# Second half of a Strassen-like product with a LoRA weight: T3's adding gathers issued before the DMAs that make T4

## What was changed

GpSimd's program for the second half is the only thing that differs: the two adding gathers of T3 are issued before the two DMAs that make T4. All waits stay with their transfers. T3's halves wait for the low parts of units 1 and 3 of product 3; T4's halves wait for the low parts of product 2 and for T2's halves to have landed.

```diff
             for half in range(2):
                 gather_after(1, "T2", half, 1, 5)
             for half in range(2):
+                gather_after(1, "T3", half, 1, 3)
+            for half in range(2):
                 make_t4(1, half)
-            for half in range(2):
-                gather_after(1, "T3", half, 1, 3)
```

## The program it belongs to

```python
# step 1: linear layer with the sequence's own weight, plus residual
w = weight[adapter_ids]
x = x + jnp.einsum('bsi,boi->bso', x, w)
# step 2: masked mean over the last axis, convolution of 5 taps over rows, gate, plus residual
mask = (jnp.arange(T)[None, :] < length[:, None]).astype(x.dtype)
y = jnp.einsum('bet,bt->be', x, mask) / length[:, None]
yc = lax.conv_general_dilated(y[:, None, :], conv_w, ...)[:, 0, :]
x = x + x * jax.nn.sigmoid(yc)[:, :, None]
```

## Where the time went without the edit

| | |
|---|---|
| time, median of 3 runs | 206.66 us (206.29 to 208.07) |
| the profiled execution | 206.62 us |
| its span on the slowest core (core 3) | 204.8 us; all cores 196.3 to 204.8 us |
| TensorE busy | 177.8 us (87%) |
| VectorE busy | 140.3 us (68%) |
| ScalarE busy | 88.5 us (43%) |
| GpSimd busy | 62.0 us (30%) |
| read from HBM, written | 29.36 MB, 4.19 MB |
| chain that ended last | DMA 39%, TensorE 36%, VectorE 9% |

### Its profile

One profiled execution on the slowest core, in us unless ns is written; L12 is line 12 of the kernel. 1 busy time (PEld: TensorE's weight loads), 2 busy tenths in 40 slices (PEclk: granted clock), 3 DMA queues, 4 the chain that ended last, 5 costly groups with the idle time before them and its releaser, 6 DMA issues.

```text
span 204.8 us, 2503 instructions; the slowest of 8 cores (196.3 to 204.8 us)
## 1 busy us (share of the span) xinstructions
PE 177.8 (87%) x746; PEld 142.1 (69%) x746; DVE 140.3 (68%) x204; ACT 88.5 (43%) x99; POOL 62.0 (30%) x47
## 2 busy tenths in 40 slices
PE   5989999258676998899999999999999438989992
PEld 4868878146455886588888888888888326778871
DVE  0219394396999845999999985594748446899171
ACT  2236390053258524658316354445435131705171
POOL 4870363000319992921410540223081000000000
PEclk9999999957999999999999999999999955999999
DMA  2999999992280089999999998069999940002877
GB/s 50 212 265 328 297 261 275 334 341 100 26 181 0 3 154 213 222 201 211 351 310 339 283 203 181 3 109 192 206 214 210 208 96 0 0 3 97 262 228 233
DMA packets 8252, 37.90 MB, mean 185 GB/s; under 512 B 1328, under 2 KB 1584, under 8 KB 5680
## 3 DMA queue, kind: packets, MB, share of 16 engines
q0 software_dynamic: 5152, 29.36, 59.9%
q1 hardware_dynamic: 3088, 8.39, 13.3%
HBM read 29.36 MB, written 4.19 MB: 164 GB/s over the span
## 4 chain that ended last, share of the span: by engine, by line
DMA 39%; PE 36%; DVE 9%; issue 7%; POOL 5%; ACT 1%; DVEq 1%; POOLq 0%; SPq 0%; ACTq 0%
PE psum L924 34%; DMA wblk<-weight,piece_at 22%; DMA xs<-x 10%; DMA x<-weight,unit_at 6%; DVE ring_lo L623 3%; POOL wblk L351 2%; DVE xs L610 2%; POOL x L351 1%; DMA adapter_i<-adapter 1%; POOL wblk L360 1%; DVE xs L641 1%; PE psum L990 1%; PE psum L980 1%; DVE junk L673 1%; DVE xs L623 1%
## 5 line engine op out<-in xcount | busy, mean ns | idle before, releaser
L924 PE MATMUL psum<-ring_hi,xs 128*128 128x512 f32 x384 | 100.3, 401 | 12.8 <-ACT ring_hi L446 10.7
L924 PEld LDWEIGHTS psum<-ring_hi,xs 128*128 128x128 f32 x384 | 73.8, 194 | 31.0 <-issue 15.7
L446 ACT CAST ring_hi<-wblk 128x1024 fp32r<-128x1024 f32 x40 | 41.8, 1050 | 48.0 <-PE psum L924 23.5
L360 POOL DMA_INDIRECT wblk<-weight,piece_at x18 | 42.0, 2333 | 65.8 <-DVE ring_lo L623 53.5
L924 PE MATMUL psum<-ring_lo,xs 128*128 128x512 f32 x192 | 54.9, 403 | 7.6 <-DVE ring_lo L623 7.6
L623 DVE TENSOR_TENSOR ring_lo<-wblk,ring_hi 128x1024 fp32r<-128x1024 f32 x40 | 48.8, 1224 | 18.0 <-ACT ring_hi L446 17.9
L924 PEld LDWEIGHTS psum<-ring_lo,xs 128*128 128x128 f32 x192 | 36.5, 193 | 18.0 <-issue 10.7
L438 ACT CAST xs<-xs 128x1024 fp32r<-128x1024 f32 x14 | 14.7, 1048 | 27.5 <-DVE xs L610 18.0
L924 PE MATMUL psum<-xs 128*128 128x512 f32 x96 | 24.1, 404 | 0.6 <-DVE xs L623 0.6
L641 DVE TENSOR_TENSOR xs<-xs,xs 128x1024 fp32r<-128x1024 f32 x14 | 17.1, 1223 | 6.8 <-ACT xs L438 6.6
L924 PEld LDWEIGHTS psum<-xs 128*128 128x128 f32 x96 | 18.4, 195 | 4.9 <-issue 1.0
(11 more groups left out here) (58 smaller groups left out, 69.5 us busy)
## 6 DMA issues: line engine op xcount, KB each, us to landing
xs<-x SPq DMA_DIRECT2D x8, 512.0 KB, 12.7
x<-wblk POOLq DMA_DIRECT2D x2, 1024.0 KB, 18.2
wblk<-wblk POOLq DMA_DIRECT2D x2, 1024.0 KB, 10.4
out<-x SPq DMA_DIRECT2D x3, 512.0 KB, 3.6
out<-x SPq DMA_DIRECT2D x4, 384.0 KB, 4.5
out<-x SPq DMA_DIRECT2D x6, 128.0 KB, 2.7
wblk<-weight,piece_at POOLq DMA_INDIRECT x18, 13.9
out<-x SPq DMA_DIRECT2D x1, 256.0 KB, 2.9
```

Of the source, the lines that this page charges most:

```text
L360: nc.gpsimd.indirect_dma_start(out=wblk[:, slot, half * PIECE:(half + 1) * PIECE], out_offset=None, in_=pieces_table, in_offset=bass.Indir ...
L446: nc.scalar.copy(hi_at(n, r, v), w_unit(n, OPERAND[r], v)).then_inc(hi_ready if in_ring(n, r, v) else last_hi, 1)
L924: mm = nc.tensor.matmul(psum[:, acc, h, :], xs[AREA[r][x_part]][:, rows], w[:, j * ROWS:(j + 1) * ROWS], start=first and j == 0, stop=last ...
```

## Measured

The edit cost 1.8% of the run time.

The kernel after the change takes 210.39 us (median of 4 runs, 209.56 to 211.5) against 206.76 us for the kernel before on the same chip: 1.0177 times, 95% interval 1.0114 to 1.0241, so 3.6 us slower. Executions in which the cores of one die got a lower TensorE clock, or that ran over 1.5% above the fastest, are left out of every ratio and of every median given here.

What follows compares the result with a forecast made beforehand. The prediction took transfers into wblk as the bound where the change acts, with a chain without slack to the end. The low part of (6, 3) starting 3.6 us later gave 206.66 + 3.6 = 210.3 us, range 208.5 to 212.3.

Steps and rivals of the forecast that it cites:

- The main cause: GpSimd's transfer queue: served in issue order at about 5.07 us each, T4's first half reaches ScalarE at 162.6 instead of 153.38 us.
- the wait is made by the engines' own order: ScalarE and VectorE keep T4's first half ahead of (6, 2) and (6, 3), so TensorE runs dry at (6, 2).
- The work behind T4's landing: VectorE's copy wait, low parts, sums and identity additions before (6, 3)'s low part: about 9.6 us, starting it 3.6 us later.
- The landing of T4's first half: In the one transfer queue, behind both T3 gathers, T4's first half was put at 162.6 us.
- Nothing is given back: TensorE's 3.77 us behind the low part of (6, 3) and everything after shift with it, by the full 3.6 us.
- The path behind the landing through unit (6, 3): VectorE's low part of (6, 3) starts at 172.2 instead of 168.56 us; TensorE and the next addition follow it.
- The way to the other side: Transfers share engines, T4's first half lands by about 157, giving about 204.7 us; faster by over 1% had chance 0.06.

## Looking back

### Why the prediction was right in time and direction, and where its steps missed

Forecast: 210.3 us, 208.5 to 212.3, slower. Measured: 210.39 us against 206.76.

T2, T3 and T4 are weight operands of the second half, each brought in two halves; T2 feeds product 6, T3 product 7 and T4 product 4. Unit 2 of product 6 is written (6, 2). e3 is VectorE's addition of product 6 to the output.

**The main cause, T4's first half lands two places later while ScalarE and VectorE stand at it in program order: right.** With the change's order but T4's first half issued first again, the kernel took 200.88 us, 0.9748 times the kernel before (0.9703 to 0.9793); with T4's first half behind both gathers of T3, as in the change, 1.0177 (1.0114 to 1.0241). Nothing else differs between these two. The transfers of T3 and T4 land one behind the other about 5 us apart, in the order of issue. Counted from T2's first gather, T4's first half landed at 21.0 us where it was issued at once, at 26.1 us with one gather of T3 ahead of it (that kernel took 1.0038 times the kernel before), and at 31.4 us with two. The Trainium skill, page "DMA: Bandwidth & Descriptors", section "Two DMAs through the same engine are not ordered", says that descriptors start in order within one queue of an engine, but that completion is not guaranteed in that order; the landings here agree with the start in order.

**That the wait is made by the engines' own order: right.** With the change's order of transfers kept, but T4's copies, low parts and sums moved behind those of T3 on ScalarE and VectorE, TensorE passed the last two units of T2 without a wait and the kernel took 1.0011 times the time before (0.9964 to 1.0059). So the transfers were no slower in a way that counts; the units of T2 and T3 had been there and stood behind a T4 that had not come. The Trainium skill says on the page "PSUM — Partial Sum Buffer", section "Engine vs sequencer instructions", that the queues of ScalarE, VectorE and GpSimd are strict FIFO. The trace agrees: ScalarE stood 11.83 us at T4's first unit and copied T2's third unit only behind it, 32.4 us after T2's first gather, where it copied that unit at 24.0 us with T4's copies out of the way.

**The work behind T4's landing: right in size.** The prediction put 9.6 us of VectorE's work between T4's landing and the low part of T2's last unit, (6, 3). It measured 9.62 us (landing 163.95, low part at 173.57). The terms as listed add up to 9.5; the rest is the time from the start of ScalarE's copy to VectorE's, 1.15 us where 1.05 was put. With T4's first half only one place back, this work still ended 0.90 us before T3's last piece came, and the kernel lost 0.4%.

**The landing of T4's first half: 0.7 us too early.** Forecast at 30.7 us behind T2's first gather, measured 31.4 in the profiled core. Over the cores it landed at 31.9 us in the mean, where T3's first half, in the same place of the queue, landed at 30.8 in the kernel before. What the last 1.1 us is was not tried.

**"Nothing is given back": wrong.** The prediction let TensorE's 3.77 us behind the low part of (6, 3) shift with it unchanged. The low part came 4.37 us later against T2's first gather (41.03 for 36.66 us), but e3 behind it only 2.71 us later (45.28 for 42.57). 1.66 us came back, since TensorE did the rest of the unit in 2.10 us instead of 3.77. Before, it had to do this right after waits of 3.92 and 2.76 us, at the lower clock; now unit (6, 2) came between, ran at the lower clock (8 matmuls in 3.72 us instead of 1.98), and the full clock was back when (6, 3) was due (4 matmuls in 1.09 us for 1.91 before). The part given back, the landing forecast too early and the later start of the slowest core (0.64 us) came out nearly even: 2.71 + 0.64 = 3.35 us, the profiled spans differ by 3.4, the medians by 3.6. The close hit of the total owes something to that luck.

**The path behind the landing through unit (6, 3): it did end last, but hardly alone.** The prediction let TensorE's wait for the low part of (6, 3) carry everything and left out that VectorE has a backlog of its own up to e3. After the change VectorE reached e3 and stood there only 0.37 us for product 6 in the profiled core, 0.35 to 1.82 us over the eight. So the predicted chain was the last by little. With T4's first four sums moved behind the low part of (6, 3), that low part came 3.1 us sooner behind the landing and nothing was gained: the kernel took 210.09 us (two runs, about 1.020 times the kernel before), and e3 and the low part of unit 3 of product 7 stayed at 13.8 and 18.0 us behind the landing, now held back by VectorE itself. With the same four sums cut to 8 of 512 columns that last low part came 1.8 us sooner and the kernel took 1.0057 times the time before (1.0012 to 1.0103; 1.010 by the plain medians) instead of 1.0177. What both chains share, and what a gain must shorten, is VectorE's work behind T4's landing.

**The way to the other side: it did not occur.** It had the transfers share the engines, so that T4's first half lands by about 157 us of the trace before, 25 us behind T2's first gather. It landed at 31.4 us, in turn. That an earlier T3 pays off is real all the same, but only with T4's first half left in front: 200.88 us.

### What to carry to other kernels

When a queue of transfers is reordered, read the program order of the engines that use the data: the transfer at which the first of them stands must not move back further than the slack behind it. Here one place of 5 us cost 0.4% while T3's last gather still came last, and both places together cost 1.8%, or, set against the same kernel with T4's first half left in front, 4.3 points. Split the change by transfers: half of it was a gain of 2.5%, hidden under the loss of the other half. And after a long wait, ask how much work the waiting engine has behind it before asking which item is due: moving items in a backlog gave nothing, removing work did.

### What the runs showed of the hardware

The granted TensorE clock in the stretch with the waits (columns: stretch, length, busy time of TensorE, its weight loads, VectorE, ScalarE, GpSimd, granted clock, DMA share, GB/s), before and then after:

```profile
161.00:170.00 9.00, 2.32 (x6) 1.27 (x5) 3.58 (x9) 2.94 (x3) 0.00 (x0) 0.71 0.59 122
170.00:180.00 10.00, 9.40 (x30) 7.23 (x31) 7.59 (x14) 4.98 (x6) 0.00 (x0) 0.75 0.00 0
```

```profile
161.00:170.00 9.00, 3.88 (x10) 3.08 (x11) 4.76 (x7) 5.78 (x6) 0.00 (x0) 0.62 0.77 159
170.00:180.00 10.00, 6.78 (x30) 5.29 (x29) 9.42 (x18) 3.48 (x5) 0.00 (x0) 1.00 0.00 0
```

A mean of 0.71 or 0.62 of full speed is a mixture of the two levels, 1.2 and 2.4 GHz. The matmuls show which applied: 8 in 1.98 us before the wait of 7.00 us and 8 in 3.72 us right after it. Although TensorE waited longer in one piece, its work on (6, 3) was faster: the low level fell on unit (6, 2), behind which TensorE had to wait another 3.23 us for (6, 3) anyway, and the full clock was there for (6, 3). Before, the low level fell on (6, 3) itself, which e3 waited for. Which unit comes first after a wait, and whether anybody waits for it, decided what the clock cost.
